# The second cross attention with query and key weights folded into one matrix, and a shifted order of work

## The edit

Scores are `(xn Wq + bq) (ctx Wk + bk)^T / 16`. The kernel after multiplies `Wq Wk^T` once (`begin_pe`, `begin_act`), with the biases as one more column and a bias vector, and then forms `tT = fold^T xn^T` for each batch and multiplies it with the context itself. The key product per batch goes; the values are multiplied directly behind the scores; VectorE and GpSimd normalise the rows two batches ahead; the folded query product stands ahead of the logits; the logits go to the bank of the transposes, and are multiplied from the kept `x3T` and not from a second copy; the router's probabilities stand ahead of the normalisation's last step; the next context is loaded once the scores have read the buffer.

```diff
@@ -1748,9 +1748,11 @@
     wq, wk, wv, rw, bqk, rb, ctxT = (v for v, _ in cross1_weights(m))
-    bqs, xn, xnT, n3 = cv.take(P, KD), cv.take(P, QT, D), cv.take(P, KD, S), cv.take(P, QT, D)
-    qT, kT, v = cv.take(P, KD, S), cv.take(P, KD, S), cv.take(P, QT, D + 1)
-    p, pT, x3_now = cv.take(P, QT, S), cv.take(P, QT, S), cv.take(P, KD, S)
+    CW = KC * CP + 1
+    fold, bias = cv.take(P, KD, CW), cv.take(CP + 1, KC, 2)
+    xn, xnT, n3 = cv.take(P, QT, D), cv.take(P, KD, S), cv.take(P, QT, D)
+    tT, v = cv.take(CP + 1, KC, S), cv.take(P, QT, D + 1)
+    p, pT = cv.take(P, QT, S), cv.take(P, QT, S)
     nmax, rec, spare, pool_spare = cv.take(P, QT), cv.take(P, QT), cv.take(P, 1), cv.take(P, 1)
@@ -1761,11 +1763,52 @@
     ctx_in = m["c1_ctx_in"]
+    fold_pe, fold_act = sem("c1_fold_pe"), sem("c1_fold_act")
     row_in, x2_ready = [sem(f"c1_row_in{i}") for i in range(4)], sem("c1_x2_ready")
...
     lg = m["logits"][:, 0:NT * E1]
+    wqT, wkT = pT.rearrange("p a b -> p (a b)").rearrange("p (d k) -> p d k", d=KD), \
+        p.rearrange("p a b -> p (a b)")[:, 0:KD * CW].rearrange("p (d c) -> p d c", d=KD)
+    CHUNK = ((0, CP + 1), (CP + 1, CW))
+
+    def begin_pe(pe):
+        for d in range(KD):
+            for k in range(KD):
+                pe.transpose(s_ps[:, d * D + k * P:d * D + (k + 1) * P], wq[:, k, d * P:(d + 1) * P], ident[:, :])
+        for d in range(KD):
+            for k in range(KC):
+                ins = pe.transpose(pt_ps[:, d * S + k * CP:d * S + (k + 1) * CP], wk[:, k, d * P:(d + 1) * P],
+                                   ident[0:CP, 0:CP])
+        ins.then_inc(fold_pe, 1)
+        pe.wait_ge(fold_act, 1)
+        for k in range(KD):
+            for d in range(KD):
+                ins = pe.matmul(o_ps[0][:, k * CW:(k + 1) * CW], tile(wqT[:, d], k), wkT[:, d, :],
+                                start=(d == 0), stop=(d == KD - 1))
+        for c, (lo, hi) in enumerate(CHUNK):
+            for d in range(KD):
+                ins = pe.matmul(o_ps[1][0:hi - lo, 2 * c:2 * c + 2], wkT[:, d, lo:hi], bqk[:, :, d],
+                                start=(d == 0), stop=(d == KD - 1))
+        ins.then_inc(fold_pe, 1)
+        pe.wait_ge(fold_act, 2)
+
+    def begin_act(act):
+        act.wait_ge(fold_pe, 1)
+        act.copy(wqT.rearrange("p d k -> p (d k)"), s_ps[:, :])
+        keys = pt_ps[:, :].rearrange("p (d c) -> p d c", d=KD)
+        act.copy(wkT[:, :, 0:CP], keys[:, :, 0:CP])
+        act.copy(wkT[:, :, CP], bqk[:, 1, :])
+        act.copy(wkT[:, :, CP + 1:CW], keys[:, :, CP:KC * CP]).then_inc(fold_act, 1)
+        act.wait_ge(fold_pe, 2)
+        act.mul(fold.rearrange("p k c -> p (k c)"), o_ps[0][:, 0:KD * CW], D ** -0.5)
+        for c, (lo, hi) in enumerate(CHUNK):
+            ins = act.mul(bias[0:hi - lo, c, :], o_ps[1][0:hi - lo, 2 * c:2 * c + 2], D ** -0.5)
+        ins.then_inc(fold_act, 1)
+
+    def nth_job(f, name):
+        return 3 * f + ("V", "T", "Q").index(name) + 1
@@ -1783,35 +1826,45 @@
+    def values(pe, cx):
+        product(pe, vl_ps, D, lambda q, k: tile(cx[0:CP + 1 - k, k], q), lambda q, k: wv[0:CP + 1 - k, k, :], KC)\
+            .then_inc(kvq_job, 1)
+
     def pe_turn(pe, b, par, first, second, third):
...
         if second:
-            ge(pe, kvq_act, 3 * b + 3)
+            ge(pe, kvq_act, 2 * b + 2)
             ge(pe, att_act, 2 * b - 1)
-            product(pe, s_ps, S, lambda q, k: tile(qT[:, k], q), lambda q, k: kT[:, k, :], KD).then_inc(att_job, 1)
+            product(pe, s_ps, S, lambda q, k: tile(tT[0:CP + 1 - k, k], q), lambda q, k: ctxT[0:CP + 1 - k, par, k, :], KC)\
+                .then_inc(att_job, 1)
         if first:
-            ge(pe, ctx_in[1 - par], 16 * ((f - (1 - par)) // 2) + 16 if isinstance(f, int) else 8 * (f - (1 - par)) + 16)
-            ge(pe, kvq_act, 3 * f)
-            product(pe, kq_ps, S, lambda i, k: tile(wk[:, k], i), lambda i, k: cx[0:CP, k, :], KC).then_inc(kvq_job, 1)
+            ge(pe, ctx_in[1 - par], 16 * ((f - (1 - par)) // 2) + 16)
+            ge(pe, v_ready, f)
+            values(pe, cx)
+            ge(pe, xn_ready, f + 1)
+            ge(pe, kvq_act, 2 * f - 1)
+            transposes(pe, xy_ps, xn).then_inc(kvq_job, 1)
         if third:
             ge(pe, n3_ready, t + 1)
-            ge(pe, ffn_act, 2 * t)
+            ge(pe, ffn_dve, t)
             transposes(pe, xh_ps, n3).then_inc(ffn_job, 1)
...
             transposes(pe, pt_ps, p).then_inc(att_job, 1)
+        if first:
+            ge(pe, kvq_act, 2 * f + 1)
+            for c, (lo, hi) in enumerate(CHUNK):
+                for k in range(KD):
+                    ins = pe.matmul(kq_ps[0:hi - lo, c * S:(c + 1) * S], fold[:, k, lo:hi], xnT[:, k, :],
+                                    start=(k == 0), stop=(k == KD - 1))
+            ins.then_inc(kvq_job, 1)
         if third:
-            ge(pe, ffn_act, 2 * t + 1)
-            ge(pe, v_ready, b + 1 if second else b)
+            ge(pe, ffn_act, t + 1)
             if 0 <= b - 3 < EARLY:
-                pe_ranks(pe, r, m, b - 3, 2 * (b - 3), 2 * (b - 3) + 2, vl_ps[:, 32:64])
-            product(pe, vl_ps, E1, lambda q, k: tile(x3_now[:, k], q),
+                pe_ranks(pe, r, m, b - 3, 2 * (b - 3), 2 * (b - 3) + 2, xh_ps[:, 32:64])
+            product(pe, xh_ps, E1, lambda q, k: x3T[:, k, t * S + q * P:t * S + (q + 1) * P],
                     lambda q, k: rw[:, k, :], KD).then_inc(ffn_job, 1)
-        if first:
-            ge(pe, xn_ready, f + 1)
-            ge(pe, kvq_act, 3 * f - 1)
-            transposes(pe, xy_ps, xn).then_inc(kvq_job, 1)
         if second:
@@ -1824,15 +1877,9 @@
                 pe.wait_ge(w_in, 48)
-                pe.wait_ge(kvq_act, 3 * B)
+                pe.wait_ge(kvq_act, 2 * B)
             for i in range(2):
                 shared_h(pe, m, 2 * (b - B + 1) + i, (kq_ps, xy_ps)[i])
-        if first:
-            ge(pe, kvq_act, 3 * f + 2)
-            product(pe, kq_ps, S, lambda i, k: tile(wq[:, k], i), lambda i, k: xnT[:, k, :], KD).then_inc(kvq_job, 1)
-            ge(pe, ffn_dve, b)
-            product(pe, vl_ps, D, lambda q, k: tile(cx[0:CP + 1 - k, k], q), lambda q, k: wv[0:CP + 1 - k, k, :], KC)\
-                .then_inc(kvq_job, 1)
@@ -1845,27 +1892,22 @@
         if first:
-            ge(act, kvq_job, 4 * f + 1)
-            for i in range(KD):
-                ins = act.activation(kT[:, i, :], kq_ps[:, i * S:(i + 1) * S], ACT.Identity, bias=bqk[:, 1, i:i + 1])
-            ins.then_inc(kvq_act, 1)
+            ge(act, kvq_job, nth_job(f, "T"))
+            act.copy(xnT.rearrange("p k s -> p (k s)"), xy_ps[:, :]).then_inc(kvq_act, 1)
         if third:
             ge(act, ffn_job, 2 * t + 1)
-            act.copy(x3_now.rearrange("p k s -> p (k s)"), xh_ps[:, :]).then_inc(ffn_act, 1)
+            act.copy(x3T[:, :, bass.ds(t * S, S)], xh_ps[:, :].rearrange("p (k s) -> p k s", k=KD)).then_inc(ffn_act, 1)
         if second:
...
             act.copy(pT.rearrange("p k s -> p (k s)"), pt_ps[:, :]).then_inc(att_act, 1)
-        if third:
-            act.copy(x3T[:, :, bass.ds(t * S, S)], xh_ps[:, :].rearrange("p (k s) -> p k s", k=KD)).then_inc(ffn_act, 1)
         if first:
-            ge(act, kvq_job, 4 * f + 2)
-            act.copy(xnT.rearrange("p k s -> p (k s)"), xy_ps[:, :]).then_inc(kvq_act, 1)
-            ge(act, kvq_job, 4 * f + 3)
-            for i in range(KD):
-                ins = act.activation(qT[:, i, :], kq_ps[:, i * S:(i + 1) * S], ACT.Identity, bias=bqs[:, i:i + 1],
-                                     scale=D ** -0.5)
+            ge(act, kvq_job, nth_job(f, "Q"))
+            for c, (lo, hi) in enumerate(CHUNK):
+                ins = act.activation(tT[0:hi - lo, c, :], kq_ps[0:hi - lo, c * S:(c + 1) * S], ACT.Identity,
+                                     bias=bias[0:hi - lo, c, 0:1])
             ins.then_inc(kvq_act, 1)
-            ge(act, kvq_job, 4 * f + 4)
+            ge(act, kvq_job, nth_job(f, "V"))
+            ge(act, att_job, 3 * b + 3)
             act.copy(v[:, :, 0:D], vl_ps[:, :].rearrange("p (q d) -> p q d", q=QT)).then_inc(v_ready, 1)
@@ -1888,17 +1930,20 @@
             ln_variance(dve, ln[0], f)
-            ge(dve, kvq_job, 4 * f - 2)
+        if 0 <= b - 2 < EARLY:
+            dve_probs(dve, r, 2 * (b - 2), 2 * (b - 2) + 2)
+        if first:
+            if f > 0:
+                dve.wait_ge(kvq_job, nth_job(f - 1, "T"))
             ln_apply(dve, ln[0], lambda q: tile1(x, f, q), lambda q: xn[:, q, :], f).then_inc(xn_ready, 1)
...
             if 0 <= b - 3 < EARLY:
-                dve_pos(dve, r, 2 * (b - 3), 2 * (b - 3) + 2, vl_ps[:, 32:64])
+                dve_pos(dve, r, 2 * (b - 3), 2 * (b - 3) + 2, xh_ps[:, 32:64])
             dve.tensor_tensor(lg[:, bass.ds(t * (QT * E1), QT * E1)].rearrange("p (q e) -> p q e", q=QT),
-                              vl_ps[:, 0:QT * E1].rearrange("p (q e) -> p q e", q=QT),
```

(24 more changed lines are left out.)

## What the kernel has to compute

```python
def _L1_xattn_ref(image_features, text_features, Wq, bq, Wk, bk, Wv, bv):
    query = jnp.einsum('bqi,ih->bqh', image_features, Wq) + bq
    key = jnp.einsum('bkt,th->bkh', text_features, Wk) + bk
    value = jnp.einsum('bkt,th->bkh', text_features, Wv) + bv
    scale = 1.0 / jnp.sqrt(jnp.asarray(HID, query.dtype))
    scores = jnp.einsum('bqh,bkh->bqk', query, key) * scale
    weights = jax.nn.softmax(scores, axis=-1)
    return jnp.einsum('bqk,bkh->bqh', weights, value)
...
x = x + _L1_xattn_ref(_layernorm(x, axis=-1), ctx_768, ...)
x = x + _L1_ffn_ref(x, ...)        # router logits = x @ router_W + router_b, softmax, top 3
```

## Where the time went without the edit

| | |
|---|---|
| time, median of three runs | 1090.53 us (1088.67 to 1092.36) |
| profiled execution | 1088.57 us, span 1086.8 us |
| mean granted TensorE clock of the span | 0.926 |
| 752 to 872 us, the stage: TensorE matmuls / VectorE / ScalarE / GpSimd busy | 108.76 / 71.53 / 45.85 / 46.47 us |
| the same stretch: granted clock, share of the DMA engines | 0.90, 0.39 |
| granted clock in 760-774, 774-788, 788-845, 845-860 us | 0.74, 0.97, 1.00, 0.89 |
| TensorE's longest waits in the stage | 5.1 us for VectorE's normalised rows (6 times), 4.4 us for the first memset (once), 2.8 us for ScalarE's copy of the transposed rows (5 times) |
| router probabilities on VectorE in turn 3 | 809.27 to 809.87 us |
| ScalarE copy of 128x512 out of PSUM in turn 3 | 0.59 us |

### Profiler output for the unedited kernel

How to read it: one execution, slowest core, us unless ns; L and a number is a source line. 1 busy time by engine, 2 the same in 40 slices (tenths; PEclk the granted TensorE clock), 3 DMA queues, 4 the chain that set the end, 5 groups by cost and what they waited for, 6 DMA issues and landing times. The chain is left out here.

```text
span 1086.8 us, 23445 instructions
## 1 busy us (share of the span) xinstructions
PE 937.3 (86%) x7994; PEld 795.1 (73%) x7995; DVE 569.0 (52%) x1668; ACT 447.7 (41%) x1008; POOL 345.2 (32%) x368
## 2 busy tenths in 40 slices
PE   7999999977898878888847999997999897999990
PEld 5677777766787767778736999996788764888870
DVE  2565566655778875887740000001378551555555
ACT  2554455432777766777712111111344320333320
POOL 3022111001345553455750111111116670444440
PEclk9999999989998998899857999998899898999995
DMA  7098999204333441344118655513335221344428
GB/s 233 9 309 290 408 425 425 127 1 107 108 114 103 138 129 59 103 137 124 60 44 308 205 180 194 184 63 116 112 112 177 82 111 45 120 127 131 125 96 314
DMA packets 80099, 169.93 MB, mean 156 GB/s; under 512 B 10385, under 2 KB 55714, under 8 KB 73858
## 3 DMA queue, kind: packets, MB, share of 16 engines
q1 hardware_dynamic: 63040, 90.51, 26.7%
q0 software_dynamic: 13632, 73.37, 17.5%
q10 hardware_dynamic: 3330, 4.76, 1.3%
HBM read 83.72 MB, written 84.89 MB: 155 GB/s over the span
## 5 line engine op out<-in xcount | busy, mean ns | idle before, releaser
L1567 POOL DMA_INDIRECT ys<-r_all,to x85 | 81.5, 959 | 263.6 <-DVE r_all L1530 159.2
L1489 PE MATMUL bank<-w_all,r_all 128*128 x616 | 146.9, 380 | 0.0
L914 ACT ACTIVATE r_all<-bank,r_all 128x256 f32<-128x256 f32 x256 | 108.9, 483 | 62.8 <-DVE r_all L965 61.6
L1489 PEld LDWEIGHTS bank<-w_all,r_all 128*128 128x128 f32 x616 | 110.6, 190 | 12.0 <-issue 0.4
L1530 DVE COPY r_all<-bank 128x256 f32<-128x256 f32 x23 | 9.8, 425 | 160.7 <-PE bank L1489 160.7
L805 PE MATMUL bank<-ident,r_all 128*128 128x128 f32 x512 | 89.4, 303 | 4.0 <-issue 4.0
L965 DVE TENSOR_REDUCE r_all<-bank 128x2 f32<-128x512 f32 x128 | 86.2, 681 | 10.1 <-PE bank L795 9.7
L971 POOL TENSOR_TENSOR r_all<-r_all 128x512 f16<-128x512 f32 x64 | 75.5, 1181 | 40.2 <-ACT r_all L921 40.1
L1455 PE MATMUL bank<-r_all,w_all 128*128 128x128 f32 x736 | 88.2, 279 | 0.0
L1455 PEld LDWEIGHTS bank<-r_all,w_all 128*128 128x128 f32 x736 | 86.4, 196 | 0.1
L921 ACT COPY r_all<-bank 128x512 f32<-128x512 f32 x128 | 76.1, 594 | 21.7 <-PE bank L805 21.1
(11 more groups left out here) (198 smaller groups left out, 1779.5 us busy)
## 6 DMA issues: line engine op xcount, KB each, us to landing
zs<-z_all POOLq DMA_DIRECT2D x15, 2304.0 KB, 21.5
w_all<-in_w SPq DMA_DIRECT2D x31, 1024.0 KB, 5.0
zs<-z_all POOLq DMA_DIRECT2D x8, 2112.0 KB, 17.3
r_all<-zs SPq DMA_DIRECT2D x62, 144.0 KB, 2.2
w_all<-in_ew SPq DMA_DIRECT2D x12, 640.0 KB, 4.8
w_all<-k_parts SPq DMA_DIRECT2D x16, 384.0 KB, 4.7
q_parts<-w_all SPq DMA_DIRECT2D x24, 128.0 KB, 2.4
k_parts<-w_all SPq DMA_DIRECT2D x8, 384.0 KB, 2.6
```

Of the source, the lines that this page charges most:

```text
L914: ins = act.activation(p[:, h % 2, q, :], s_ps[h % 2][:, q * S:(q + 1) * S], ACT.Exp, bias=nmax[:, h % 2, q:q + 1])
L1489: ins = pe.matmul(y_ps[p][:, 0:D], hT[:, p, i, :], w2[:, bass.ds(e * (MK * D) + i * D, D)], start=(i == 0), stop=(i == MK - 1))
L1567: pool.indirect_dma_start(ys, bass.IndirectOffsetOnAxis(m["to"][:, j:j + 1], 0), y[:, u, :], None).then_inc(y_out[u], 16)
```

## On the chip

Slower: a run takes 0.77% more time than it did.

The kernel after took 1100.51 us (median of six, 1095.91 to 1101.8), the kernel before, in as many runs, 1090.05 us. The ratio is 1.0077, with a 95% interval of 1.0056 to 1.0097: slower by 10.5 us between the medians, by 8.4 us (6 to 11) by the ratio. All ratios are taken over fast runs, so one execution of 2318.49 us, of the third kernel under Experiments, stays out of its ratio. The profiled executions span 1097.8 and 1086.8 us, 11.0 apart.

What follows compares the result with a forecast made beforehand. It opened with TensorE setting the pace but held routed turns to VectorE's loop, no gain. First turn -2.8, fold +2, unrouted turns -0.3 or so each and end -0.6 gave about -2 us: 1088.5 us, range 1081 to 1096.

Steps and rivals of the forecast that it cites:

- the three outcomes: Chances for the whole kernel: faster 0.37, same 0.42, slower 0.21.
- the removed product would not be on the path: Each turn: 1.89 us of TensorE work goes, but VectorE's loop keeps routed turns at about 12.2 us, no gain.
- The prediction's opening: Changed stage: TensorE sets the pace, with one batch taking about 11.9 us.
- The first turn: First turn of the stage: falls from 13.36 to about 10.5 us by earlier normalised rows, -2.8 us.
- The fold ahead of it: Before the first turn: transposes, copies and products near 8 us, about 5.5 hidden, costing about +2 us.
- The turns without routing: Turns that carry no routing work: each loses 0.3 us or so.
- The sum: Whole kernel: the gains and costs together come to about -2 us.
- strongest rival: TensorE's clock falls in 2 us idle; query product and logits double: +3 us in five turns, 1105 us; slower 0.21.
- The end: End of the stage: gains 0.6 us.

Runs made afterwards that it cites:

- the third kernel under Experiments: The kernel after, with idle products in TensorE's two waits and the router logits ahead of the folded query product: 1089.63 us, ratio 0.9999.

## Review

### Why the prediction was wrong

The prediction was 1088.5 us, in a range of 1081 to 1096, with no measurable change as the likeliest of the three outcomes; the kernel after took 1100.51 us against 1090.05. The main cause is TensorE's granted clock. With one product less per batch TensorE waits twice in each of turns 3 to 6, 0.9 to 1.0 us for VectorE's normalisation and 1.37 us for the exponentials. Behind the second wait the clock has fallen, the transposes take 1.11 us instead of 0.66, and the folded query product, in which the clock rises again, takes 3.0 us instead of 1.97. That work lies on the path that sets the turn: VectorE waits 2.12 us for the logits behind it in turn 4. In turn 2, where the first wait was 0.25 us and the second 1.36, the granted clock stayed at 1.00. With five small idle products put into these two waits, and nothing else changed, the granted clock stayed at 1.00 in turns 3 to 6, these four routed turns fell from 54.74 us in sum to 49.20, and the kernel took 1090.38 us, as much as the kernel before (ratio 1.0002, 0.9987 to 1.0017).

Point by point:

- **That the removed product would not be on the path: right.** By a loop from VectorE's maximum over the exponentials, the query product and the logits back to VectorE, the prediction put the routing step at 5.2 us behind the maximum and the routed turn at 12.2 us. With the idle products, at full clock, the step came at 5.20 us in turn 4 (818.51 to 823.71) and the turns took 12.16 to 12.47 us, against 11.91 to 12.15 before. The prediction's opening, that TensorE sets the pace here, does not fit: from the maximum of turn 3 to that of turn 7 of the kernel before VectorE waited 5.0 us for GpSimd, in eight waits, and for TensorE only 0.36 us, ahead of the first of these maxima.
- **The first turn, -2.8 us for the earlier normalisation of its rows: right** (-2.92). Where the folding was done alone, with the order as before and the rows normalised one batch ahead, that turn took 13.55 us. Part of the gain is clock, which the prediction did not name: the granted clock of this turn went from 0.87 to 1.00, and its attention product from 2.98 to 1.90 us. **The fold ahead of it, +2 us: near** (+2.64).
- **The turns without routing, about -0.3 us each: mixed.** Turn 1 measured -0.65 us; turn 2, in which part of the routing runs already, +0.31.
- **The clock: the step that failed.** The sum took the durations of the kernel before, read at a granted clock of 1.00, into a turn in which TensorE idles some 2 us. The prediction named the fall of the clock only as its strongest rival, 3 us in five turns and 1105 us, and left it out of the sum and the range. The clock did fall, in turns 3 to 6 (granted 0.87 to 0.88), for the transposes behind the second wait and part of the query product, at a cost of 1.4 us a turn, about half of the rival's price: the logits kept their 1.04 us. Against the kernel with the idle products that is 5.5 us over the four turns, and 1.4 us more in the tail, where the attention product took 3.71 us instead of 1.99. These 6.9 us are most of the 8.5 us between the two profiles; 0.45 us lie ahead of the stage and 1.2 us behind it, and nothing here gives a reason for these.
- **The end, -0.6 us: wrong as it ran.** From the last maximum to the tile table it measured +1.51 us, at a granted clock of 0.81, and +0.12 with the idle products, at 0.87 as in the kernel before. With the logits put back ahead of the query product as well, the clock there was 1.00 and the stretch took 23.91 us, 2.2 less than before. What the earlier probabilities of the router give is not separated from the clock.
- **Not the order.** With the logits put back ahead of the query product, the routing step came at 4.1 to 4.9 us in turns 3 to 6, and yet the kernel took 1104.65 us: the clock fell in every other turn (granted 0.78), and those turns took 15.3 to 15.5 us against 12.0 to 12.1. With that order and the idle products together it took 1089.63 us, and turns 3 to 6 took 11.98 to 12.18 us. With the folding alone in the old order it took 1104.28 us, every turn 13.5 to 13.6 us, because the attention product then stood behind the waits, at 3.2 to 3.6 us instead of 1.9.

Without the clock loss in its turns the whole change is worth about nothing: +2.7 us for the fold, -3.2 in turns 0 to 2, +0.9 in turns 3 to 6 and +0.1 at the end, by the profile with the idle products. With the logits put back too, and a granted clock of 1.00 from turn 0 to the tile table, the stage took 2.5 us less than in the kernel before (125.01 instead of 127.52 us), which the time of the kernel (1089.63 us) does not show. VectorE's work sets the routed turn with or without the product: before, with its waits for GpSimd; with the idle products, with a wait for the logits too (0.71 us in turn 4).

The Trainium skill, "TensorE: Matmul & The Clock Gate", Part 1: The HAM clock gate, says that "the default state is throttled, and activity releases the throttle". The trace agrees: idle products that compute nothing of use gave back 10.1 us. The Trainium skill, in the same page's section "A second HAM failure mode: psum-queue depth-cycling", tells of a kernel whose short idle times between groups of matmuls let the clock swing between its two levels. The trace agrees as to the short idle times: here the transposes behind such a wait took 1.11 us at one level and 0.66 at the other.

Two parts stay open. Why waits of this size bring the clock down in one turn and not in another is not shown: with the logits put back alone it fell in every other turn behind the same waits within 0.1 us. And in all five profiles with the changed stage, the stage began 2.2 to 3.9 us later than in the one profile of the kernel before, although the code ahead of it is the same; the granted clock between 200 and 400 us was 0.91 in these and 0.93 in that one. Two of these five kernels were as fast as the kernel before over ten executions each, though their stages began 2.2 and 3.9 us later, so this is not the 10 us. Whether it is a cost of the change or chance of a single profile is not shown.

### What to carry to other kernels

Before work is taken off TensorE, look at what ends the turn: if another engine's loop does, the freed time becomes waits, and the sum must be made at both clock levels for the work that stands behind those waits. A cheap test of a suspected clock loss is to put products of no use into the waits; if the granted clock, the durations behind the waits and the time all come back, as here, it was the clock, and not the order or the dependency.

### What the runs showed of the hardware that was not expected

- Two waits of 0.9 and 1.4 us in a turn of about 12 us were enough to bring the clock down for the transposes and part of the query product behind them (1.11 and 3.0 us instead of 0.66 and 1.97), and the clock came back within the same turn: the logits and the attention product of turn 4 ran at 1.04 and 1.98 us. With 0.25 and 1.36 us, in turn 2 of the same kernel, it did not fall.
- Where the half clock lands decides its price. Behind the waits of the kernel after it cost 1.4 us a turn; with the logits first it came only every other turn and cost 3.3 us there (15.3 against 12.0 us), since two long products of the loop ran in it.
